# Context kept resident, keys and scores as one product per two tiles, and batch 0's latents ahead of the others

**Profiler page.** One profiled execution on the slowest core, in us unless ns is written; L12 is line 12 of the kernel. 1 busy time (PEld: TensorE's weight loads), 2 busy tenths in 40 slices (PEclk: granted clock), 3 DMA queues, 4 the chain that ended last, 5 costly groups with the idle time before them and its releaser, 6 DMA issues.

```text
span 141.2 us, 2871 instructions
## 1 busy us (share of the span) xinstructions
PE 124.3 (88%) x718; PEld 98.1 (69%) x718; DVE 108.0 (77%) x485; ACT 91.6 (65%) x265; POOL 60.8 (43%) x127
## 2 busy tenths in 40 slices
PE   5949799998998988899989799889699998689981
PEld 2238575686887876797788598778599996455550
DVE  1295787879999999799999799999563468683890
ACT  3024758996686876976966977968897924132290
POOL 3001345452745836747638549449357022000070
PEclk9995999999999999999999999999999999999998
DMA  3970100102102022021021134000000000000002
GB/s 70 303 265 0 45 31 17 62 0 77 63 13 79 3 71 75 2 74 62 13 74 41 33 100 122 0 0 0 0 0 5 2 0 0 0 0 0 7 0 74
DMA packets 5020, 6.30 MB, mean 45 GB/s; under 512 B 385, under 2 KB 2705, under 8 KB 5010
## 3 DMA queue, kind: packets, MB, share of 16 engines
q1 hardware_dynamic: 4832, 5.97, 12.9%
q10 hardware_dynamic: 146, 0.20, 0.8%
q0 software_dynamic: 32, 0.01, 0.0%
HBM read 5.92 MB, written 0.26 MB: 44 GB/s over the span
## 4 chain that ended last, share of the span: by engine, by line
DVE 41%; PE 27%; issue 16%; ACT 7%; DMA 4%; DVEq 1%; POOL 1%; ACTq 0%; POOLq 0%
DVE stt L844 9%; DVE bst L838 7%; PE pY L721 5%; DMA xin<-x 4%; DVE stt L841 3%; ACT prob L415 2%; ACT wex L543 2%; DVE stt L845 2%; PE pT L811 2%; DVE mk L915 2%; PE pS L654 1%; DVE nb L847 1%; DVE masked L947 1%; PE pS L577 1%; DVE zl L878 1%
## 5 line engine op out<-in xcount | busy, mean ns | idle before, releaser
L415 ACT ACTIVATE prob<-pS,guard,nr 128x128 f32<-128x128 f32 x128 | 48.0, 468 | 0.2 <-PE pS L615 0.2
L336 POOL TENSOR_SCALAR zt<-xctx,rs,nm 128x127 f32<-128x127 f32 x64 | 29.2, 466 | 40.2 <-DVE nm L952 32.8
L721 PE MATMUL pY<-prob,zt 128*128 128x256 f32 x128 | 30.8, 383 | 1.5 <-ACT y L443 1.5
L721 PEld LDWEIGHTS pY<-prob,zt 128*128 128x128 f32 x128 | 23.0, 190 | 4.7 <-ACT y L443 1.3
L317 POOL TENSOR_TENSOR zTl<-zT,zTh 128x256 fp32r<-128x256 f32 x32 | 22.7, 729 | 6.5 <-ACT zTh L439 6.5
L597 PE MATMUL pK<-wproj,zT 128*128 128x128 f32 x128 | 18.2, 285 | 4.5 <-DVE zT L932 4.5
L597 PEld LDWEIGHTS pK<-wproj,zT 128*128 128x128 f32 x128 | 15.6, 191 | 7.7 <-DVE zT L932 4.7
L611 PE MATMUL pS<-qwh,zTh 128*128 (+1 forms) x64 | 18.9, 306 | 0.0
L612 PE MATMUL pS<-qwl,zTh 128*128 (+1 forms) x64 | 17.4, 282 | 0.0
L615 PE MATMUL pS<-qwh,zTl 128*128 (+1 forms) x64 | 15.8, 288 | 0.0
L844 DVE SCALAR_TENSOR_TENSOR stt<-bst 128x4 f32<-128x4 f32 x17 | 13.9, 816 | 0.1
(11 more groups left out here) (210 smaller groups left out, 202.1 us busy)
## 6 DMA issues: line engine op xcount, KB each, us to landing
xctx<-ctx SPq DMA_DIRECT2D x16, 256.0 KB, 3.1
wexp<-experts SPq DMA_DIRECT2D x1, 512.0 KB, 5.2
w<-later SPq DMA_DIRECT2D x1, 324.0 KB, 5.5
w<-first SPq DMA_DIRECT2D x1, 259.0 KB, 5.5
xin<-x SPq DMA_DIRECT2D x1, 256.0 KB, 5.3
out<-xmid SPq DMA_DIRECT2D x1, 256.0 KB, 2.3
bc<-bcast ACTq DMA_DIRECT2D x1, 196.0 KB
w1b<-second SPq DMA_DIRECT2D x1, 128.0 KB, 5.6
```

The costliest lines, as they stand in the source:

```text
L336: nc.gpsimd.tensor_scalar(zt[:, i, t, 0:P - 1], xctx[:, i, t, 0:P - 1], rs[:, i % 2, t:t + 1], nm[:, i % 2, t:t + 1], ALU.mult, ALU.add).t ...
L415: last = nc.scalar.activation(prob[:, k, n // H, (n % H) * P:(n % H + 1) * P], pS[k % 2][:, n, :], ACT.Exp, bias=guard[:, 0:1], scale=nr[: ...
L721: last = mm(pY[:, 0:H * P], zt[:, i, t, :], prob[:, i, t, :], start=(i == 0 and t == 0), stop=(i == GPB - 1 and t == TG - 1))
```

**Starting point.**

| | us |
|---|---|
| median of 3 runs | 143.91 |
| lowest and highest | 142.34 and 144.18 |
| span of the profiled execution | 141.2 |
| TensorE busy, of the span | 124.3 |
| VectorE busy | 108.0 |
| ScalarE busy | 91.6 |
| GpSimd busy | 60.8 |

**Computes.**

```python
xn = layernorm(x, ln_x_g, ln_x_b)              # context, 4 x 2048 x 128
ln = layernorm(latents, ln_l_g, ln_l_b)        # latents, 4 x 128 x 128
q = ln @ W_q
kv = concatenate([xn @ W_kv, ln @ W_kv], axis=1)
k, v = kv[..., :INNER], kv[..., INNER:]        # split into 2 heads
qn = rmsnorm(q, q_gamma) * SCALE
kn = rmsnorm(k, k_gamma)
sim = einsum('bhid,bhjd->bhij', qn, kn)        # masked, then softmax
out = einsum('bhij,bhjd->bhid', softmax(sim), v)
x = x + out @ W_out + b_out
x = x + linear_attention(layernorm(x))         # decay 0.99, as products
x = x + top_2_of_8_experts(layernorm(x))
```

**Change tried.** The loop over groups becomes 32 units of two tiles, written out. The whole context has its own place in SBUF, is loaded in six chunks with no wait for a free buffer, and its statistics are taken by chunk. Keys and scores of a tile are one product of 384 columns, three times in fp32r; a unit fills a pair of PSUM banks, and three pairs form a ring in which the latents' and weights' products (AFTER) take turns. Transposes are rounded to zTh directly from PSUM, and VectorE subtracts from PSUM. The inverse roots of the keys' norms come from a power on GpSimd. Of odd units VectorE scales the scores and one exponential takes them all; of even units the four exponentials stay. VectorE normalises one tile in four. Only batch 0's latents stand ahead of the first unit. The order of the products in the tail stays; its norm writes its own tile.

```diff
+AFTER = {2: "q", 4: "qT", 6: "qw", 9: "ql", 12: "sim", 15: "sum", 18: "w2", 21: "g2"}
+RING = []
+for _u in range(NU):
+    RING.append(_u)
+    if _u in AFTER:
+        RING.append(AFTER[_u])
+PLACE = {user: n for n, user in enumerate(RING)}
...
-        pK = [ps(f"pK{i}", [P, TG * P]) for i in range(2)]
-        pS = [ps(f"pS{i}", [P, TG * H, P]) for i in range(2)]
+        R = ps("R", [P, 6, 512])
...
+        CHUNKS = [(0, 4), (4, 8), (8, 16), (16, 32), (32, 48), (48, 64)]
...
 # GpSimd
+            def rsqrt(dst, src):
+                n = src.shape[1]
+                return nc.gpsimd.tensor_tensor(dst, src, mhalf[:, 0:n], ALU.pow)
...
+            def unit_rsqrt(u):
+                pool.wait_ge(s_kss, u + 1)
+                rsqrt(nr[:, u, :], kss[:, u, :]).then_inc(s_nr, 1)
+
+            for u in range(NU):
+                g = u // 2 + 2
+                unit_rsqrt(u)
...
+                if g < NG:
+                    pool.wait_ge(s_lns, chunk_of(g) + 1)
+                    for t in (pool_tiles(g)[0:2] if u % 2 == 0 else pool_tiles(g)[2:3]):
+                        normalise(t)
...
 # ScalarE
+            def high_part(g):
+                act.wait_ge(s_T, g + 1)
+                nc.scalar.copy(zTh[:, g % 2], pT[:]).then_inc(s_hi, 1)
+
+            def square(u):
+                act.wait_ge(s_KS, u + 1)
+                nc.scalar.activation(ksq[:, u % 2, :].rearrange("p (t d) -> p t d", d=P), pair(u)[:, :, 0:P],
+                                     ACT.Square).then_inc(s_sq, 1)
+
+            def probabilities(u):
+                p = prob[:, u % 5]
+                if u % 2 == 0:
+                    act.wait_ge(s_nr, u + 1)
+                    for n in range(TU * H):
+                        t, h = n // H, n % H
+                        last = nc.scalar.activation(p[:, t, h * P:(h + 1) * P], bank(u, t)[:, P + h * P:P + (h + 1) * P],
+                                                    ACT.Exp, bias=guard[:, 0:1], scale=nr[:, u, n:n + 1])
+                else:
+                    act.wait_ge(s_sc, u // 2 + 1)
+                    last = nc.scalar.activation(p.rearrange("p t n -> p (t n)"), ss[:, u // 2 % 2, :], ACT.Exp,
+                                                bias=guard[:, 0:1])
+                last.then_inc(s_P, 1)
...
+            for u in range(NU):
...
+                square(u)
...
+                if u % 2 == 0 and u // 2 + 1 < NG:
+                    high_part(u // 2 + 1)
...
+                if u > 0:
+                    probabilities(u - 1)
...
 # TensorE
+            def keys_and_scores(u):
+                b, k = u // UPB, u // 2 % 2
+                free(u)
...
+                pe.wait_ge(s_hi, u // 2 + 1)
+                at = [bank(u, t)[:, 0:QW] for t in range(TU)]
+                hi_, lo_ = [[z[:, k, u % 2 * TU + t, :] for t in range(TU)] for z in (zTh, zTl)]
+                for t in range(TU):
+                    mm(at[t], hi_[t], qh[:, b, :], start=True, stop=False)
+                    mm(at[t], hi_[t], ql[:, b, :], start=False, stop=False)
+                pe.wait_ge(s_lo, u // 2 + 1)
+                for t in range(TU):
+                    last = mm(at[t], lo_[t], qh[:, b, :], start=False, stop=True)
+                last.then_inc(s_KS, 1)
...
+            for u in range(NU):
+                keys_and_scores(u)
+                if u % 2 == 0 and u // 2 + 1 < NG:
+                    transposes(u // 2 + 1)
+                if u >= LAG:
+                    sums(u - LAG)
...
+                if u == 2:
+                    free("q")
+                    pe.wait_ge(s_lTc, 2)
+                    for b in range(1, B):
+                        last = mm(blocks(bank("q", 0))[:, b - 1, :], zlT[:, b, :], wproj[:, 0, :])
+                    last.then_inc(s_q, 1)
+                    for b in range(B):
+                        last = mm(blocks(bank("q", 1))[:, b, :], zlT[:, b, :], wproj[:, 1, :])
+                    last.then_inc(s_kl, 1)
...
 # VectorE
+            def low_part(g):
+                dve.wait_ge(s_hi, g + 1)
+                v.tensor_tensor(zTl[:, g % 2], pT[:], zTh[:, g % 2].bitcast(F32), ALU.subtract).then_inc(s_lo, 1)
...
+            def scaled_scores(u):
+                dve.wait_ge(s_nr, u + 1)
+                v.tensor_tensor(ss[:, u // 2 % 2, :].rearrange("p (t h n) -> p t h n", t=TU, h=H),
+                                pair(u)[:, :, P:QW].rearrange("p t (h n) -> p t h n", h=H),
+                                nr[:, u, :].rearrange("p (t h o) -> p t h o", t=TU, o=1).to_broadcast([P, TU, H, P]),
+                                ALU.mult).then_inc(s_sc, 1)
...
+            for u in range(NU):
+                g = u // 2
+                sums_of_squares(kss[:, u, :], ksq[:, u % 2, :], s_sq, u + 1, s_kss)
+                if u > 1 and u % 2 == 0:
+                    scaled_scores(u - 1)
+                if u % 2 == 0 and g + 1 < NG:
+                    low_part(g + 1)
...
+                if u % 2 == 1 and g + 2 < NG:
+                    for t in vector_tiles(g + 2):
+                        normalise(t, chunk_of(g + 2))
```

More of the change, by code:

```diff
@@ L41 @@
 TG = 4
+TU = 2
 TPB = S2 // P
-GPB = TPB // TG
-NG = B * GPB
+NT = B * TPB
+NG = NT // TG
+NU = NT // TU
+UPB = NU // B
+LAG = 3
+QW = P + H * P
 LN_EPS = 1e-5
@@ L83, in build @@
         wexp = sb("wexp", [P, E, P])
-        mask8 = sb("mask8", [P, B, TPB], U8)
-        maskf = sb("maskf", [P, B, TPB])
+        mask8 = sb("mask8", [P, NT], U8)
+        maskf = sb("maskf", [P, NT])
+        amat = sb("amat", [P, 2, P])
+        wproj = sb("wproj", [P, 2, P])
+        wT = sb("wT", [P, 2, 2, P])
+        vo = sb("vo", [P, 2, H, P + 1])
+        gcol = sb("gcol", [P, 1])
+        mhalf = sb("mhalf", [P, TPB])
+        warm = sb("warm", [P, 512])
+        xctx = sb("xctx", [P, NT, P])
+        zt = sb("zt", [P, NT, P])
+        bst = sb("bst", [P, NT, 6])
+        lnt = sb("lnt", [P, 4, NT])
+        cmean = sb("cmean", [P, NT])
+        cvar = sb("cvar", [P, NT])
+        cpow = sb("cpow", [P, NT])
+        cl, cy, ct0, ct1 = [sb(n, [P, NT]) for n in ("cl", "cy", "ct0", "ct1")]
+        rs = sb("rs", [P, NT])
+        nm = sb("nm", [P, NT])
+        zTh = sb("zTh", [P, 2, TG, P], F32R)
+        zTl = sb("zTl", [P, 2, TG, P], F32R)
+        qh = sb("qh", [P, B, QW], F32R)
+        ql = sb("ql", [P, B, QW], F32R)
+        ksq = sb("ksq", [P, 2, TU * P])
+        kss = sb("kss", [P, NU, TU * H])
+        nr = sb("nr", [P, NU, TU * H])
+        ss = sb("ss", [P, 2, TU * H * P])
+        prob = sb("prob", [P, 5, TU, H * P])
         xin = sb("xin", [P, B, P])
@@ L233, in build @@
                 "var2", "rsq2", "z3", "T3", "T3c", "logit", "logc", "dif", "exp", "we", "e", "scaled",
-                "sum", "acc")}
+                "sum", "acc", "b2")}
         PARTS = [(0, B // 2), (B // 2, B)]
-        o_banks = [pT[:].rearrange("p t d -> p (t d)"), pK[0][:, :], pK[1][:, :]]
+        K0, K1 = [blocks(bank(NU - 3, k)) for k in range(2)]
+        SA, SB_ = [blocks(bank(NU - 2, k)) for k in range(2)]
+        SC, SD = [blocks(bank(NU - 1, k)) for k in range(2)]
+        PT, PY = pT[:], blocks(pY[:])
@@ L266, in has_keys, with group_tiles, pool_tiles @@
[L266 to L276, removed]
+        def group_tiles(g):
+            return [g * TG + t for t in range(TG)]
+        def pool_tiles(g):
+            return group_tiles(g)[0:2] if g == 0 else group_tiles(g)[0:3]
@@ L279, in _, with vector_tiles, pool_done, vector_done @@
+        def vector_tiles(g):
+            return group_tiles(g)[2:4] if g == 0 else group_tiles(g)[3:4]
+        def pool_done(g):
+            return sum(len(pool_tiles(i)) for i in range(g + 1))
+        def vector_done(g):
+            return sum(len(vector_tiles(i)) for i in range(g + 1))
+        def chunk_of(g):
+            return [n for n, (a, z) in enumerate(CHUNKS) if a <= g * TG < z][0]
+        block = ctx.enter_context(nc.Block())
         @block.sync
         def _(sp):
-            sp.dma_start(xin[:], x.rearrange("b s d -> s b d")).then_inc(s_x, 16)
@@ L282, in _ @@
[L282 to L292, removed]
@@ L294, in _, with load_ctx @@
-            load(-1, 0)
-            sp.dma_start(w1b[:], second).then_inc(s_w1b, 16)
-            load(-1, 1)
-            sp.dma_start(w2[:], later).then_inc(s_w2, 16)
[L298 to L302, removed]
+            def load_ctx(n):
+                a, z = CHUNKS[n]
+                b, lo, hi = a // TPB, a % TPB, (z - 1) % TPB + 1
+                sp.dma_start(xctx[:, a:z, :], ctx_x[b].rearrange("(p t) d -> p t d", p=P)[:, lo:hi, :])\
+                    .then_inc(s_ctx[n], 16)
@@ new lines, in _ @@
+            sp.dma_start(xin[:, 0, :], x[0]).then_inc(s_x[0], 16)
+            load_ctx(0)
+            sp.dma_start(xin[:, 1:B, :], x[1:B].rearrange("b s d -> s b d")).then_inc(s_x[1], 16)
+            load_ctx(1)
+            sp.dma_start(bc[:], bcast.partition_broadcast(P)).then_inc(s_bc, 16)
+            load_ctx(2)
+            load_ctx(3)
```

(216 more changed lines are left out.)

875 lines of the change are left out of this document (373 added, 502 removed).

**Predicted.** TensorE was to bound the loop: 15 us start, 76 for sixteen groups, 13 for latent and weight products, 2 draining make 106; the tail brings 132 of span, plus 2.7 is 134.7, less overlap: 134 us, between 127 and 141.

**Effect.** Slower: a run takes 10.9% more time than it did.

| | before | after |
|---|---|---|
| median, us | 143.56 (142.34 to 144.18) | 158.76 (158.34 to 159.95) |
| ratio, 95% interval | | 1.109 (1.101 to 1.117) |
| span of the profiled execution, us | 141.2 | 156.6 |
| mean granted TensorE clock | 0.985 | 0.946 |

A forecast was written before the change was run, and what follows sets the result against it.

The forecast's parts named there:

- The step that failed: In the group loop, TensorE was expected to set the pace; sixteen groups were put at 76 us.
- TensorE's 4.7 us a group: TensorE's work per group in the loop: 2.16 us score products, 1.91 us sums and 0.66 us transposes.
- the forecast's span: Whole kernel: 106 us to the end of draining, 132 us with the tail; the median was taken 2.7 us above.
- The start: Before the loop: only batch 0's queries stand ahead, so it starts near 15 us, some 9 us earlier than the old one.
- The products between the units: Other batches' latents and the weight products, now in the loop: some 13 us added, less where they fill waits.
- The rival that was named: Power on GpSimd, once per unit: at 2.6 us each, GpSimd needs 6.6 us a group, kernel about 151 us; slower: 0.06.
- Draining and tail: After the loop: 2 us of draining, then a tail of 26 us that the change leaves alone.

**Why the prediction was wrong.**

**The main cause.** The loop was not paced by TensorE's work, as the forecast had it, but by work that each engine finished only in the step in which the next needed it, queued behind something slower. Two such places made 10.6 of the 15.2 us by which the kernel became slower: with GpSimd's third tile of a group put ahead of the power (the inverse root of the key norms), and the context's statistics taken up to four units sooner, nothing else changed, the kernel took 148.18 us instead of 158.76. The tile alone made 8.1 us (150.66 us), the statistics alone 2.7 us (156.04 us). In the kernel as changed TensorE sat idle 11.1 us before transposes until GpSimd's tiles came, and with the tile moved 3.9 us.

**The step that failed** is "I expect TensorE to set the pace". It was drawn from how much work each engine would have: TensorE's 4.7 us a group was taken for the fullest, and so for the pace. The changed kernel's engines were all less full than 80%, and the groups with no other product between them still took 5.27 us. With the tile moved they took 4.51 us. So the reckoning of TensorE's work was close, and what it left out was the order within the queues of the others.

**Where the forecast's span was passed.** It was 132 us, the measured one 156.6, 24.6 us more. The first two groups took 20.5 us (first products at 13.7 us, third group's at 34.2) where 9.5 were reckoned, the next thirteen 86.7 where 61.5 were, together 23 us more than the forecast with its 13 us for the latents' and weights' products. With both moves the span was 145.6 us, still 13.6 above the forecast. What these are stays open: in that trace TensorE still sat idle 9.5 us until exponentials and scalings had freed its PSUM banks, and the one reordering that was tried on them gained nothing.

**The start** at about 15 us was right: the first unit's products began at 13.7 us. But the kernel wasn't 9 us ahead for long. The third group started only 3.8 us ahead of the old one's, for its units waited 2.3 and 3.3 us for GpSimd's first tiles, and the clock was low meanwhile: the granted clock was 0.62 from 13 to 31 us, where the old kernel had 1.00 from 16 us on. The forecast priced this stretch at the full clock. Moving the tile brought the third group's start 3.6 us forward.

**The products between the units**, of the other batches' latents and of weights, were put at 13 us in the loop. In the trace the eight take about 12.7 us of TensorE (the first of them partly at the lower clock), so the term was sized well. With both moves in, leaving out five of the eight, which take 8.1 us, brought the span from 145.6 to 134.9 us, 10.7 us less (one run without them). In the kernel as changed the same five cost only 2.9 us (155.82 us without them, one run): a wait for something else ran beside them, and that run's granted clock was lower, 0.900 after 0.946; the two were not told apart. That is why leaving work out first looked harmless. These products are not by themselves why the kernel is slower than the old one, for the old one does the same work, before 38 us, with TensorE busy 13.4 of the 14 us from 24 us on; what it costs there was not measured. But with both moves the 10.7 us for five of them are as much as the 10.5 us by which the new kernel's first group starts sooner. The 4.6 us by which the kernel with both moves is still slower than the old one were not traced to one cause.

**The ring's places**: PSUM banks are used in turn, so a product waits until the unit three places before it has been read. The forecast didn't count this, and it was the first suspect. The trace had 9.7 us of TensorE waiting for exponentials queued behind the next squares. With the exponentials put ahead of the squares the kernel took 158.16 us instead of 158.76, and 148.72 instead of 148.18 once the other two places were mended. The wait went elsewhere both times, so this order is worth nothing that the runs can show. What the places cost in the mended kernel is not shown.

**The rival that was named**, the power on GpSimd, had the right instruction and the wrong mechanism. It was priced as load: 2.6 us each would have been needed. It took 1.01 us, and GpSimd was busy 72 of 157 us. With a 0.20 us operation in its place the span fell by 4.1 us all the same (one run), since 0.8 us of delay stood in front of a tile that TensorE was waiting for.

**Draining and tail**: the last group with its draining was put at 4.7 + 2 us. From the start of its products to the last copy of sums it took 9.5 us, against 7.1 before. The tail took 26.3 us, as reckoned.

**What to carry to other kernels.**

Work per engine and step gives a floor, not a pace: before taking the fullest engine for the limit, follow one buffer once round all queues and ask, at each instruction, what stands ahead of it that it doesn't need. An instruction whose inputs are long there (here a tile to normalise, a chunk's statistics) belongs ahead of one that waits for the newest result. And a wait that the profile puts at 10 us is not 10 us to be had: moving it may just show the next one, so the experiments have to be stacked, and a cost that seems small beside other waits has to be measured again when they are gone.

**What the runs showed of the hardware.**

A power on GpSimd, one tensor to another, costs by its columns: 1.01 us for 4 and 1.64 us for 8 elements in each partition, where a product with a constant on 4 took 0.20 us.

The clock of TensorE fell after a wait that looks short. In the run without the five products it had sat idle for 3.39 us before 71.91 us, after 4.5 us of nearly unbroken work; afterwards the same products that were 0.17 us apart came 0.32 us apart, and the granted clock of that stretch was 0.50, the lower of the two levels (1.2 GHz), between stretches at 0.91 and 0.92 (from : to, length, busy us and count of five engines, clock, DMA share, GB/s):

```profile
64.00:72.00 8.00, 4.56 (x25) 4.04 (x26) 6.00 (x25) 3.58 (x10) 3.82 (x8) 0.91 0.01 3
72.00:76.00 4.00, 4.00 (x13) 3.64 (x14) 0.82 (x2) 1.21 (x2) 1.73 (x3) 0.50 0.00 0
76.00:84.00 8.00, 7.44 (x37) 6.36 (x35) 5.16 (x15) 5.40 (x14) 4.31 (x6) 0.92 0.00 0
```

So such a wait cost its own length and then some microseconds at half speed. Not every wait did: after the 1.9 us of idle time before 100.02 us in the changed kernel the granted clock was 1.00 from 100 to 104 us. The old kernel, whose TensorE waited 0.6 us at most at a time from 18 us to the end of its loop, had 1.00 from 16 us to there.

One thing did get cheaper as a matter of course. In the old kernel a VectorE instruction with two inputs on 128x4 elements took 1.34 us in nine of its 17 times, each of them begun 0.1 us after GpSimd had begun its pair of subtractions of two 128x256 operands, and it ended with the pair: begun at 42.82 us, it ended at 44.16, the pair of 1.42 us begun at 42.72 at 44.14. Seven other times it took 0.15 to 0.17 us; the mean was 816 ns. With that subtraction gone from GpSimd the same form on 128x16 took 0.18 us. The Trainium skill, page "GPSIMD Engine Reference", section "Key points", states that GpSimd shares its SBUF interfaces with VectorE and that they contend when a VectorE instruction has two SBUF inputs; the two traces agree. What this was worth is not shown: the new loop waited for other things, but the chain that ended last in the old kernel ran through these instructions for 9% of its span.
